# Decoder layer on eight cores: K and Q copies shared by ScalarE and VectorE, five native K pieces, a new load order

**Profiler page.** The page is one execution under the profiler, slowest core; times in us unless marked ns, Lnnn a source line. Parts: engine busy times, 40 slices in busy tenths (PEclk is TensorE's granted clock), DMA queues, the critical chain, the costliest instruction groups (busy, mean ns, idle before and its releaser), DMA issues.

```text
span 145.0 us, 2442 instructions; the slowest of 8 cores (143.9 to 145.0 us)
## 1 busy us (share of the span) xinstructions
PE 138.0 (95%) x846; PEld 120.2 (83%) x846; DVE 115.5 (80%) x167; ACT 99.9 (69%) x201; POOL 4.4 (3%) x14
## 2 busy tenths in 40 slices
PE   3999997999999999999999999999999999999981
PEld 3997695998888889888899898998888888788970
DVE  0072533889799999999967999999999999992882
ACT  3060120285685999999999998699999999960210
POOL 3010000400000000000000000000000000000100
PEclk9999999999999999999999999999999999999997
DMA  4899999999999999999999999999999990000002
GB/s 105 224 272 337 311 332 349 389 303 330 353 341 339 358 332 350 355 326 353 328 314 317 330 327 323 336 373 326 335 326 356 348 317 41 0 0 5 2 0 72
DMA packets 7501, 39.25 MB, mean 271 GB/s; under 512 B 961, under 2 KB 1217, under 8 KB 3394
## 3 DMA queue, kind: packets, MB, share of 16 engines
q1 hardware_dynamic: 7346, 38.97, 80.3%
q10 hardware_dynamic: 144, 0.13, 0.3%
HBM read 38.84 MB, written 0.26 MB: 270 GB/s over the span
## 4 chain that ended last, share of the span: by engine, by line
PE 77%; DMA 11%; DVE 4%; SPq 4%; issue 1%; POOL 0%; DVEq 0%; ACT 0%
PE bank L384 17%; PE bank L386 17%; PE bank L385 17%; DMA wo<-in_w_o 11%; PE bank L466 7%; PE bank L390 6%; PE bank L520 5%; PE bank L506 5%; SPq L307 1%; PE bank L448 1%; SPq L303 1%; PE bank L565 1%; SPq L321 1%; DVE acc L781 1%; DVE rows L792 1%
## 5 line engine op out<-in xcount | busy, mean ns | idle before, releaser
L809 DVE TENSOR_TENSOR w_lo<-w,w_hi 128x1024 fp32r<-128x1024 f32 x52 | 61.6, 1219 | 2.1 <-ACT w_hi L652 1.9
L652 ACT CAST w_hi<-w 128x1024 fp32r<-128x1024 f32 x52 | 52.9, 1048 | 8.2 <-DMA w<-in_weights 8.2
L466 PE MATMUL bank<-ctx,w 128*128 128x128 f32 x192 | 23.3, 275 | 0.0
L466 PEld LDWEIGHTS bank<-ctx,w 128*128 128x128 f32 x192 | 22.5, 192 | 0.6 <-issue 0.5
L384 PE MATMUL bank<-w_hi,ctx_hi 128*128 128x512 f32 x40 | 16.6, 414 | 0.0
L386 PE MATMUL bank<-w_hi,ctx_lo 128*128 128x512 f32 x40 | 15.7, 393 | 0.0
L385 PE MATMUL bank<-w_lo,ctx_hi 128*128 128x512 f32 x40 | 15.6, 390 | 0.0
L384 PE MATMUL bank<-w_hi,ot_hi 128*128 128x512 f32 (+1 forms) x36 | 14.0, 390 | 0.0
L386 PE MATMUL bank<-w_hi,ot_lo 128*128 128x512 f32 (+1 forms) x36 | 13.3, 369 | 0.0
L385 PE MATMUL bank<-w_lo,ot_hi 128*128 128x512 f32 (+1 forms) x36 | 13.3, 369 | 0.0
L384 PE MATMUL bank<-w_hi,rows_t_hi 128*128 128x512 f32 x32 | 13.3, 415 | 0.0
(11 more groups left out here) (145 smaller groups left out, 213.0 us busy)
## 6 DMA issues: line engine op xcount, KB each, us to landing
w<-in_weights SPq DMA_DIRECT2D x31, 1024.0 KB, 18.4
bias<-in_pos_bias SPq DMA_DIRECT2D x8, 256.0 KB, 18.2
w<-in_weights SPq DMA_DIRECT2D x2, 512.0 KB, 7.6
ffn<-in_w_base SPq DMA_DIRECT2D x1, 1024.0 KB, 18.0
qkv<-in_w_qkv SPq DMA_DIRECT2D x2, 384.0 KB, 7.8
ffn<-in_w_routed SPq DMA_DIRECT2D x1, 272.0 KB, 19.4
x_rows<-in_x SPq DMA_DIRECT2D x1, 256.0 KB, 5.8
ctx<-in_ctx_t SPq DMA_DIRECT2D x1, 256.0 KB, 6.5
```

Source lines behind the costliest of these rows:

```text
L466: ins = pe.matmul(to[:, cols(m)], slot_raw[s][:, at:at + P], ctx_raw[:, cols(c)], start=c == 0 and m == 0, stop=c == KC - 1, skip_group_ch ...
L652: act.copy(slot_hi[j % HI_SLOTS][:, at], slot_raw[i % SLOTS][:, at]).then_inc(hi_ready, 1)
L809: dve.tensor_tensor(slot_lo[i % SLOTS][:, at], slot_raw[i % SLOTS][:, at], slot_hi[j % HI_SLOTS][:, at].bitcast(F32), ALU.subtract).then_i ...
```

**Timings so far.**

| what | value |
|---|---|
| time, median of 3 runs | 146.52 us (146.12 to 146.73) |
| profiled execution: its time, its span | 146.78 us, 145.0 us |
| spans of the eight cores | 143.9 to 145.0 us |
| busy: TensorE, its weight loads, VectorE, ScalarE | 138.0 (95%), 120.2 (83%), 115.5 (80%), 99.9 us (69%) |
| granted TensorE clock, mean of the cores | 0.992 to 1.000 |
| DMA | 39.25 MB; GB/s in the first seven slices of 3.6 us: 105 224 272 337 311 332 349 |
| `w_hi` copies on ScalarE, `w_lo` subtractions on VectorE | 52 each, mean 1.05 and 1.22 us |
| share of the span in the chain that ended last | TensorE 77%, DMA 11%, VectorE 4% |

**Reference program.**

```python
def _L0_attn_ref(x, Wqkv, bqkv, Wo, bo):            # one head of 128
    qkv = einsum('bsc,cf->bsf', x, Wqkv) + bqkv;  q, k, v = split(qkv)
    return (softmax(q @ k.T / sqrt(128)) @ v) @ Wo + bo
def _L0_xattn_ref(hidden_states, key_value_states, attention_mask, position_bias, ln_weight, w_q, w_k, w_v, w_out):
    x = _rmsnorm(hidden_states, ln_weight)           # 32 heads of 128
    h_q, h_k, h_v = x @ w_q.T, key_value_states @ w_k.T, key_value_states @ w_v.T
    score = einsum('bqhd,bkhd->bhqk', h_q, h_k) + position_bias
    score = where(m, softmax(where(m, score, -inf)), 0)
    return hidden_states + einsum('bhqk,bkhd->bqhd', score, h_v) @ w_out.T
def _L0_ffn_ref(x, base_W, router_W, lora_A, lora_B):
    base = x @ base_W.T
    w_dense = top-2 of softmax(x @ router_W.T), rescaled to sum 1      # 8 experts
    mid = einsum('bsd,edr->bser', x, lora_A) * w_dense                 # rank 16
    return base + einsum('bser,erd->bsd', mid, lora_B) * 2
x = x + attn(layernorm(x));  x = x + xattn(layernorm(x), ctx, mask);  x = x + ffn(layernorm(x))
```

**Change tried.** The order of the pieces changes; K0, K1, K2, K5 and K7 are native, where K0 to K3, K5 and K6 were. ScalarE takes K0 out of its bank and makes the second copy of K4, Q0, Q3 and Q6. There are 7 raw and 4 high slots where there were 8 and 3, and the rings of K and V and of the bias shrink by one. x, the given rows and w_qkv are fetched ahead of K0, whose first two quarters have loads of their own, and ctx and w_o stand ahead of K2. Warm-up products read zeros that VectorE writes, and there are more of them in the own attention; K0 starts behind the own scores. In the feed-forward part each router and LoRA product (136 columns) also carries 136 columns of the base projection, the rest of the base (376 columns) is one product where it was two, and the output is stored as 376 and 136 columns.

```diff
-    "K0 K1 K2 K3 V0 Q0 Q1 Q2 K4 Q3 Q4 Q5 V1 V2 V3 K5 V4 Q6 O0 O1 K6 V5 K7 Q7 O2 V6 O3 O4 V7 O5 O6 O7 "
+    "K0 K1 K2 Q0 Q1 K3 Q2 Q3 V0 K4 Q4 Q5 V1 V2 Q6 K5 Q7 K6 V3 O0 K7 V4 O1 V5 O2 V6 O3 O4 V7 O5 O6 O7 "
...
-DIRECT = {("K", 0), ("K", 1), ("K", 2), ("K", 3), ("K", 5), ("K", 6)}
+DIRECT = {("K", 0), ("K", 1), ("K", 2), ("K", 5), ("K", 7)}
...
-TAKEN_BY = {piece: "dve" if piece in DIRECT else "act" for piece in PRODUCTS}
+DIRECT_BY_DVE = {("K", 1), ("K", 2), ("K", 5), ("K", 7)}
+TAKEN_BY = {piece: "dve" if piece in DIRECT_BY_DVE else "act" for piece in PRODUCTS}
...
+KEPT_BY_ACT = {("K", 4), ("Q", 0), ("Q", 3), ("Q", 6)}
+KEPT_BY = {piece: "act" if piece in KEPT_BY_ACT else "dve" for piece in TURNS}
+KEPT_AS = {piece: [p for p in TURNS if KEPT_BY[p] == KEPT_BY[piece]].index(piece) + 1 for piece in TURNS}
+
+SLOTS = 7
+HI_SLOTS = 4
+KV_RING = 4
 OT_RING = 4
-BIAS_RING = 3
+BIAS_RING = 2
...
-        "first.0 x ctx given qkv.0 qkv.1 bias.0 first.1 piece.1 mask piece.2 wo piece.3 piece.4 piece.5 piece.6",
-        "piece.7 bias.1 piece.8 piece.9 piece.10 bias.2 piece.11 piece.12 piece.13 piece.14 piece.15 piece.16",
-        "bias.3 piece.17 piece.18 ffn.0 bias.4 piece.19 ffn.1 piece.20 piece.21 bias.5 piece.22 ffn.2 piece.23",
-        "bias.6 piece.24 piece.25 piece.26 piece.27 piece.28 bias.7 piece.29 piece.30 piece.31",
+        "x given.0 qkv.0 qkv.1 first.0 piece.1 ctx first.1 mask wo first.2 piece.2 piece.3 piece.4 piece.5 bias.0",
+        "piece.6 piece.7 piece.8 bias.1 piece.9 piece.10 piece.11 bias.2 piece.12 piece.13 bias.3 piece.14",
+        "piece.15 bias.4 piece.16 piece.17 ffn.0 piece.18 bias.5 piece.19 piece.20 piece.21 piece.22 ffn.1 bias.6",
+        "piece.23 ffn.2 piece.24 piece.25 piece.26 bias.7 piece.27 piece.28 piece.29 piece.30 piece.31",
...
-        "warm_up.9 warm_up.10 project.K.0.0 own_rows project.K.0.1 warm_up.5 own_qkv spread_rows own_turn_qk",
-        "project.K.0.2 own_scores project.K.0.3 project.K.1.0 own_turn project.K.1.1 own_weigh project.K.1.2",
-        "own_out project.K.1.3 project.K.2.0 project.K.2.1 project.K.2.2 project.K.2.3 cross_rows project.K.3.0",
-        "project.K.3.1 project.K.3.2 project.K.3.3 project.V.0.0 project.V.0.1 project.V.0.2 project.V.0.3",
...
+        "warm_up.9 warm_up.7 own_rows warm_up.4 own_qkv spread_rows own_turn_qk warm_up.2 own_scores warm_up.3",
+        "project.K.0.0 own_turn project.K.0.1 own_weigh warm_up.1 own_out project.K.0.2 project.K.0.3",
+        "project.K.1.0 project.K.1.1 project.K.1.2 cross_rows project.K.1.3 project.K.2.0 project.K.2.1",
+        "project.K.2.2 project.K.2.3 project.Q.0.0 project.Q.0.1 project.Q.0.2 project.Q.0.3 warm_up.1",
+        "project.Q.1.0 turn.Q.0 project.Q.1.1 project.Q.1.2 scores.0 project.Q.1.3 project.K.3.0 project.K.3.1",
+        "turn.Q.1 project.K.3.2 project.K.3.3 project.Q.2.0 project.Q.2.1 project.Q.2.2 turn.K.3 scores.1",
+        "project.Q.2.3 project.Q.3.0 turn_probs.0 turn.Q.2 project.Q.3.1 project.Q.3.2 project.Q.3.3",
...
+        "project.V.7.0 project.V.7.1 turn_probs.7 project.V.7.2 project.V.7.3 project.O.5.0 project.O.5.1 weigh.7",
+        "project.O.5.2 project.O.5.3 project.O.6.0 project.O.6.1 sum_columns project.O.6.2 project.O.6.3 ffn",
...
-        "ctx given_high own_rows own_turn_qk own_exp own_turn own_weigh high.0.0 cross_rows high.0.1 high.1.0",
-        "high.1.1 high.2.0 take.V.0 high.2.1 take.Q.0 high.3.0 high.3.1 take.Q.1 high.4.0 high.4.1 take.Q.2",
...
+        "given_high own_rows own_turn_qk own_exp ctx own_turn own_weigh take.K.0 cross_rows high.0.0 high.0.1",
+        "high.1.0 high.1.1 take.Q.0 high.2.0 keep.Q.0 high.2.1 take.Q.1 high.3.0 high.3.1 exp.0 take.K.3 high.4.0",
+        "high.4.1 normalise.0 take.Q.2 high.5.0 turn_probs.0 high.5.1 high.6.0 take.Q.3 high.6.1 keep.Q.3",
+        "high.7.0 take.V.0 high.7.1 exp.1 high.8.0 take.K.4 high.8.1 weigh.0 keep.K.4 high.9.0 high.9.1 take.Q.4",
...
-        "own_norm ctx_low given_low own_qkv bias_x mask bias_mask.0 own_top keep.K.0 own_inverse own_out keep.K.1",
-        "cross_norm keep.K.2 low.0.0 cross_low low.0.1 keep.K.3 low.1.0 low.1.1 low.2.0 low.2.1 bias_mask.1",
...
+        "zeros own_norm given_low own_qkv bias_x own_top own_inverse mask ctx_low own_out cross_norm cross_low",
+        "keep.K.1 low.0.0 low.0.1 keep.K.2 low.1.0 low.1.1 bias_mask.0 low.2.0 low.2.1 scores.0 low.3.0 low.3.1",
+        "keep.Q.1 inverse.0 low.4.0 low.4.1 keep.K.3 bias_mask.1 low.5.0 keep.Q.2 low.5.1 low.6.0 low.6.1",
...
-        FFN_AT = (0, HALF_PIECE, PIECE, PIECE + KC * ROUTED, PIECE + KC * ROUTED + C)
-        ffn_hi = sb("ffn_hi", [P, FFN_AT[4]], F32R)
-        ffn_at = region(FFN_AT[4])
-        ffn_raw, ffn_lo = put("ffn", ffn_at, [P, FFN_AT[4]]), put("ffn_lo", ffn_at, [P, FFN_AT[4]], F32R)
+
+
+        BASE_AT, LORA_B_AT, FFN = KC * ROUTED, KC * ROUTED + PIECE, KC * ROUTED + PIECE + C
+        FFN_PART = (slice(BASE_AT, BASE_AT + HALF_PIECE), slice(BASE_AT + HALF_PIECE, LORA_B_AT), slice(0, BASE_AT),
+                    slice(LORA_B_AT, FFN))
...
-        ROUTED_BANK, FFN_BANK = PRODUCT_BANK[0], (PRODUCT_BANK[1], SCORES)
+        ROUTED_BANK, BASE_BANK = PRODUCT_BANK
+
+        OUT_PART = ((BASE_BANK, slice(0, C - ROUTED), slice(ROUTED, C)),
+                    (ROUTED_BANK, slice(ROUTED, 2 * ROUTED), slice(0, ROUTED)))
...
-            def fetch_first(h):
-                at = cols(h, HALF_PIECE)
-                sp.dma_start(slot_raw[0][:, at], weights[0][:, at]).then_inc(first_loaded[h], 16)
+            def fetch_first(n):
+
+                at = slice(C * n, C * (n + 1) if n < 2 else PIECE)
+                sp.dma_start(slot_raw[0][:, at], weights[0][:, at]).then_inc(first_loaded[n], 16)
...
-            sp.dma_start(out[:, 0:C // 2], acc[:, 0:C // 2]).then_inc(out_stored[0], 16)
+            sp.dma_start(out[:, ROUTED:C], acc[:, ROUTED:C]).then_inc(out_stored[0], 16)
...
-                pe.wait_ge(ident_ready, 1)
+                pe.wait_ge(zeros_ready, 1)
                 for _ in range(n):
-                    pe.matmul(WARM[:, 0:P], ident[:, :], ident[:, :], start=True, stop=True)
+                    pe.matmul(WARM[:, 0:P], mid[:, :], mid[:, :], start=True, stop=True)
...
+                def routed_and_base(part, c):
+
+                    first = part[:, ROUTED * c:ROUTED * (c + 1)]
+                    away = BASE_AT + C * c - ROUTED * c
+                    return bass.AP(first.tensor, first.offset, [list(first.ap)[0], [away, 2], [1, ROUTED]])
+
                 def routed_half(h):
-                    at = [slice(PIECE + ROUTED * c, PIECE + ROUTED * (c + 1)) for c in range(KC)]
-                    to = ROUTED_BANK[:, 0:ROUTED]
+                    to = ROUTED_BANK[:, 0:2 * ROUTED]
                     pe.wait_ge(rows_t_hi_ready, 2 + h)
                     for c in (2 * h, 2 * h + 1):
                         for part in ffn_s:
-                            pe.matmul(to, rows_t[0][:, cols(c)], part[:, at[c]], start=c == 0 and part is ffn_s[0],
-                                      stop=False, skip_group_check=True)
+                            pe.matmul(to, rows_t[0][:, cols(c)], routed_and_base(part, c),
+                                      start=c == 0 and part is ffn_s[0], stop=False, skip_group_check=True)
                     pe.wait_ge(rows_t_lo_ready, 2 + h)
                     for c in (2 * h, 2 * h + 1):
-                        ins = pe.matmul(to, rows_t[1][:, cols(c)], ffn_s[0][:, at[c]], start=False, stop=c == KC - 1,
-                                        skip_group_check=True)
+                        ins = pe.matmul(to, rows_t[1][:, cols(c)], routed_and_base(ffn_s[0], c), start=False,
+                                        stop=False, skip_group_check=True)
                     return ins
 
                 def base(c):
-                    for h, to in enumerate(FFN_BANK):
-                        at = slice(C * c + C // 2 * h, C * c + C // 2 * (h + 1))
-                        three_pass(to[:, 0:C // 2], [t[:, cols(c)] for t in rows_t], [t[:, at] for t in ffn_s],
-                                   c == 0, False)
+                    at = slice(BASE_AT + C * c + ROUTED, BASE_AT + C * (c + 1))
+                    three_pass(BASE_BANK[:, 0:C - ROUTED], [t[:, cols(c)] for t in rows_t], [t[:, at] for t in ffn_s],
+                               c == 0, False)
...
+                elif (kind, g) in DIRECT:
+                    after(act, scores_done, g - KV_RING + 1)
+                    to = kt[g % KV_RING]
                 else:
                     after(act, turned, TURN[kind, g] - 1)
                     to = taken[TURN[kind, g] % 2]
                 act.copy(to[:, :], PRODUCT_BANK[PRODUCT[kind, g] % 2][:, :]).then_inc(product_taken["act"], 1)
+
+            def keep(kind, g):
+                act.wait_ge(turned, TURN[kind, g] + 1)
+                after(act, scores_done, g - (1 if kind == "Q" else KV_RING - 1))
```

(128 more changed lines are left out.)

**Predicted.** The prediction took TensorE to bound the kernel from 8.6 us to the feed-forward tail. Its terms summed as 146.5 - 0.9 (start) - 0.3 (pieces) - 0.2 (tail) = 145.1 us, range 143.6 to 146.7.

**Effect.** About level: a run takes 0.29% more time than it did.

The changed kernel takes 146.72 us (median of 16; before, 146.42 us of 16): ratio 1.0029, 95% interval 1.0016 to 1.0041. It was forecast 1.4 us faster and is 0.3 us slower. The profiled execution took 146.89 us with a span of 145.1 us, where before it was 146.78 and 145.0.

The account below looks back on a forecast made before the run.

Parts of the forecast that it names:

- the start: Start of the kernel: less time without useful TensorE work, 0.9 us saved.
- five native pieces for six: Weight pieces: a native one takes TensorE 3.57 us, a split one 3.3 us; one native fewer saves 0.3 us.
- the tail: Feed-forward part: extra columns nearly free, half as many base products, mostly hidden under VectorE's router chain; 0.2 us saved.
- TensorE bounds the kernel, so count its work: From 8.6 us to the feed-forward tail: TensorE is 95% busy, so its work and the start without work were counted.
- The feared wait for loads or splitting: Between 30 and 60 us: pieces split too late stall TensorE 2.5 us, giving 147.6 us; chance of slower 0.13.
- the time without useful work at the start: Start: 8.6 + 2.3 = 10.9 us before; 15 - 5.4 + 0.4 = 10.0 us after.
- The wait for w_o before: Start of the kernel before: TensorE waits 1.02 us for w_o, counted as lost and no longer late afterwards.
- 0.4 us without useful work behind K0's start: Start of the changed kernel: 0.4 us added to the offset for later warm-ups.
- the 15 us forecast: Start of the changed kernel: K0 needs ctx, said to land between 14 and 16.5 us, say 15.
- The lag behind that landing time: Loads before: w_o ended 4.8 MB but landed at 6.2 MB moved; half to all of this lag was applied to ctx.

Follow-up runs that it names:

- the run without a wait for ctx at K0: Changed kernel with the load and TensorE order of the start as before, Q0 fourth, K0 loaded in halves, 25 warm-up products ahead of K0: 168.75 us, not comparable.
- the run that did wait for ctx: Changed kernel with the load and TensorE order of the start as before, Q0 fourth, K0 load in quarters, 19 warm-up products: 154.5 us, ratio 1.0535.

**Why the prediction was wrong.**

The forecast was 145.1 us for 146.5: 0.9 us from the start, 0.3 us from five native pieces for six, 0.2 us from the tail (the feed-forward part and what leads to it). The measured ratio is 1.0029 (1.0016 to 1.0041), 0.3 us slower. By the means over the eight cores of one execution each, the start gives 0.22 us and the pieces 0.12; the tail takes back 0.33 us up to the issue of the last store and 0.12 us behind it. The main cause of the outcome is that a gain of about 0.3 us ahead of the feed-forward part is all there was, and the new feed-forward part takes it back: with that part put back the changed kernel has a ratio of 0.9983 (0.9969 to 0.9997), and that part alone makes the kernel before slower, 1.0021 (1.0006 to 1.0036).

**TensorE bounds the kernel, so count its work: right.** In the changed kernel it has no idle time between 30 and 131 us, at a granted clock of 1.00, and the tail begins earlier by what is saved at the start and between it and the tail: 131.02 us for 131.36 on the mean core. The feared wait for loads or splitting with seven slots and a fuller ScalarE did not come; from the fourth piece (K3 before, Q0 after) to the tail it is 102.79 us for 102.91.

**The start gives 0.9 us: the term that was mis-sized.** On the mean core the fourth piece starts 0.22 us earlier (28.23 for 28.45), and two executions of the same old start differ by 0.2 us (28.45 and 28.25). The forecast took the time without useful work at the start from 10.9 to 10.0 us, and both ends were off:

- The wait for w_o before, 1.02 us, was read on the slowest core of one execution; over its eight cores the waits were 1.02, 0.29 and six times nothing, 0.16 us on the mean core. That is 0.9 us less to win.
- Before, 19.86 us pass from K0's start to K3's on the mean core: 10.7 us of K0 to K2 (twelve quarters at 0.89), 7.2 us of own attention and turns, 1.28 us of warm-up, the 0.16 us, and 0.5 us more in short waits that the forecast put at nothing (the longest, 0.57 us on one core, is for the own probabilities).
- Afterwards the forecast counted 0.4 us without useful work behind K0's start. From K0 to Q0 it is 13.72 us, for 10.7 us of K0 to K2 and 1.8 us of the own attention and the turn: 1.2 us go to the load of K0's second quarter (0.31 on the mean core), a warm-up product, and the round trip over ScalarE's copies.
- K0 came at 14.5 us, 0.5 us earlier than the 15 us forecast.

Together 0.9 - 0.9 + 0.5 - 0.8 + 0.5 = 0.2 us. That K0's start came out so near was in part luck, because it was forecast as the landing of ctx, at 14 to 16.5 us. Ctx landed at 12.4 to 13.4 us and TensorE waited for it on no core; with K1 loaded later it landed at 9.4 to 10.2 us and K0 still started at 14.8. What sets K0's start is the list of products ahead of it, own scores and warm-up. The lag behind that landing time was also taken between two units, 4.8 MB of 2^20 bytes and 6.2 MB of 10^6 bytes (it is 1.1 MB, not 1.4). Loading K1 later took TensorE's waits for loads away on every core and started Q0 0.16 us earlier, though not the tail (131.06 us), since two cores lost 0.6 and 1.0 us on the way for a reason that the trace doesn't show. So the loads cost 0.2 us at most.

**What the new start does buy is another thing.** The forecast treated start and pieces as separate terms. They are not: with TensorE's order and the loads of before, but Q0 fourth, four cores with a mean granted clock of 0.98 to 0.99 end 5.0 us later than the changed kernel's mean core. Between the turn of the normed rows and Q0's first product they wait 3.2 us for copies and subtractions that native K3 and V0 used to cover, and the clock falls to 0.50 after that wait. The new order moves the own attention ahead of the K pieces (the slowest core turns the rows at 23.8 us, not at 28.7), so K1's last quarter and K2 cover this. It pays for putting Q0 directly behind K2, and with 0.22 us gained besides that is nearly all it does. That splitting K3 needs it is argued and not shown: no run puts V0, which doesn't read the rows, in K3's place.

**Five native pieces save 0.3 us: not shown to be wrong, nor confirmed.** 0.12 us less lies between the fourth piece and the tail, with a further warm-up product of 0.13 us in it, so 0.25 us together. K3 made native again gave 103.4 us for that stretch, with its own wait taken off, against 102.8, so 0.6 us more; that kernel's splitting and copies run in another order as well, and this can only be read as an upper bound.

**The tail gives 0.2 us: wrong in sign.** It was right that 136 more columns cost little each and that the base then needs half as many products. But the twelve router products took 1.83 us for 1.45 (sums of the chain's rows, one core each, in the kernel before with the new part and in the changed one with the old part) in front of VectorE's router chain, which sets the end. Fewer base products between the halves won most of it back, so the turn of the new rows to the gates' result grew by 0.08 to 0.09 us only; the rest of what the base saved went into TensorE's wait for the gates, 0.76 us in the changed kernel and 0.1 us before. Behind the gates the part of 376 columns delays VectorE's first sum by another 0.14 to 0.15 us (1.11 us from the first LoRA product for 0.97). In all the way from the tail's first product to the last store's issue is 0.23 us longer with the new part, whether it is added to the kernel before or taken from the changed one. From that issue to the end, three kernels that store 376 and 136 columns take 2.39 to 2.44 us and two that store halves 2.26 and 2.30: 0.1 us more. With a weight load for each, one product of 136 columns starts every 0.11 us and one of 272 every 0.12 to 0.13, so the columns added were cheap but not free. The Trainium skill, "TensorE: Matmul & The Clock Gate", section "LDWEIGHTS (loading the stationary operand)", puts a weight load at its columns over 1.2 GHz, by which an estimate for 128 columns is 107 ns; the trace agrees, by the spacing of 0.11 us of the narrow products.

**What stays open.** Another 0.1 us of the tail comes with the rest of the change, whichever feed-forward part is in it (10.82 us for 10.73, 11.05 for 10.96). The traces place it in one step: VectorE starts the sum of the second half of the new rows 0.34 us after its subtraction for the first half before, and 0.45 us after it in the changed kernel, though TensorE has finished that half equally early. Both have the same value on all eight cores, and with either feed-forward part. The rows of the slowest cores, before and then after:

```profile
135.13 0.42 DVE L890 TENSOR_TENSOR rows_t_lo<-bank,rows_t_hi 128x256 fp32r<-128x256 f32 x1 [0.20 <-ACT rows_t_hi L704]
135.47 0.47 DVE L904 SCALAR_TENSOR_TENSOR acc<-bank,has_key,x_biased 128x256 f32<-128x256 f32 x1
```

```profile
134.55 0.42 DVE L932 TENSOR_TENSOR rows_t_lo<-bank,rows_t_hi 128x256 fp32r<-128x256 f32 x1 [0.21 <-ACT rows_t_hi L743]
135.00 0.48 DVE L946 SCALAR_TENSOR_TENSOR acc<-bank,has_key,x_biased 128x256 f32<-128x256 f32 x1
```

The code of the two instructions is the same, and no run shows why the second one starts later. The ratio with the old feed-forward part put back and the ratio with the new one alone multiply to 1.0004, below the measured 1.0029 by somewhat more than their intervals explain. Both were measured in a later comparison, in which the kernel before took 146.6 us and not 146.42. The traces of single executions show 0.1 us of net loss on the mean core.

**What to carry to other kernels.**

Read a wait on all cores before it becomes a term of a sum: the page shows the slowest core of one execution, and that core is slowest because of such waits. When work is merged to save instructions, ask on which side of the chain that ends last the saving falls; here the cost fell ahead of the router chain and much of the saving behind it, into idle time. And before a piece of filler work is shortened or moved, list what it covered: order, loads and filler make one term, not three.

**What the runs showed of the hardware.**

A wait of TensorE can cost more than its length, and not on every core. With Q0 fourth behind the old start, a core waited 3.22 us at full clock, issued its first products of 512 columns every 0.23 us, and from about 1.3 us after the wait every 0.43 us (timeline of TensorE, core 4 of the run without a wait for ctx at K0), at a granted clock of 0.50, 1.2 GHz of 2.4. In the run that did wait for ctx, the clock fell to 0.50 with the same wait of 3.22 us on all eight cores. The stretch from Q0 to the tail was 104.4 us for 102.8, so the fall cost 1.6 us:

```profile
32.80 0.39 PE L404 MATMUL bank<-w_hi,rows_t_hi 128*128 128x512 f32 x1
33.03 0.51 PE L405 MATMUL bank<-w_lo,rows_t_hi 128*128 128x512 f32 x1
33.34 0.63 PE L406 MATMUL bank<-w_hi,rows_t_lo 128*128 128x512 f32 x1
33.77 0.63 PE L404 MATMUL bank<-w_hi,rows_t_hi 128*128 128x512 f32 x1
```

The Trainium skill, "TensorE: Matmul & The Clock Gate", section "Wait — 56ns, not 53.3ns?", gives 427 ns cold and 216 ns warm for 512 columns; the trace agrees on the first and is 0.02 us over the second.

With K3 native again, the waits of the cores ahead of the first scores, for ScalarE's second copy of Q0, can be set against what followed. Cores 3 and 6 waited 1.88 and 2.57 us and lost 1.6 us each in the stretch up to the tail (105.0 us for 103.4, the wait taken off), at a granted clock of 0.50 from 38 to 40 us; core 7 waited 2.46 us, core 4 1.75 us, and both lost nothing. The lines of TensorE's timeline on core 6, then on core 7:

```profile
36.70 1.55 PE L528 MATMUL bank<-kt,qt 128*128 128x128 f32 x8 [2.57 <-ACT qt L708]
```

```profile
35.54 1.16 PE L528 MATMUL bank<-kt,qt 128*128 128x128 f32 x8 [2.46 <-ACT qt L708]
```

The kernel's time, that of its slowest core, was 151.1 us, while the six cores without the fall had spans of 145.8 to 146.5 us. So in a kernel on eight cores an occasional gap is paid at the price of the unlucky core.
